# Windowed attention on one core: a step over a pair of patches, with the scores as 32x32 squares

### Which function is being tuned?

```python
qkv = (win @ qkv_w.T + qkv_b).reshape(-1, L, 3, HEADS, HD).transpose(2, 0, 3, 1, 4)
q, k, v = (qkv[0], qkv[1], qkv[2])
attn = jnp.einsum('bhld,bhmd->bhlm', q, k) * SCALE
bias = rpb_table[REL_IDX].reshape(L, L, HEADS).transpose(2, 0, 1)
attn = jax.nn.softmax(attn + bias[None], axis=-1)
out = jnp.einsum('bhlm,bhmd->bhld', attn, v).transpose(0, 2, 1, 3).reshape(-1, L, C)
out = out @ proj_w.T + proj_b
...
x_lpe = (conv2d(x, lpe_w, groups=C, pad=1) + lpe_b.reshape(1, C, 1, 1)) * lpe_scale * noise_mask
x_attn_img = x_attn.transpose(0, 3, 1, 2) + x_lpe
freq2 = dct2(x_attn_img)
gate = jax.nn.sigmoid(5.0 * (jnp.abs(freq2) - freq2.mean(axis=(2, 3), keepdims=True)))
y = batchnorm(conv2d(x + idct2(freq2 * gate), fr_w), bn2_g, bn2_b)
return jax.nn.gelu(y, approximate=False)
```

### Which lines change?

A step `G` now holds one pair of patches and four heads, so a strip has 8 steps. The last 16 queries of both patches and four heads share one chunk, which makes nine chunks per step in place of two times five. Each head's 128 x 144 scores are formed by four products of 32 queries each. q, k and the transposed probabilities have one buffer in place of two, the scores three in place of four, and the banks of PSUM are shared out anew. The diff, cut to its core (normalise is GpSimd's; of the four functions named step, the two shown first and second are ScalarE's and VectorE's, the last is TensorE's):

```diff
-LC = 5
-QN = 2 * L + 16
+LC = 2 * HG + 1
+FEW = L - 128
+QN = 2 * L + 64
...
-NT = NP * 4
+NT = NP * 2
...
-        k_sb = [carve("a", CT, 2 * L) for _ in range(2)]
-        v_sb = [carve("a", 2 * C + CT * HD) for _ in range(2)]
+        k_sb = carve("a", CT, 2 * L)
+        v_sb = [carve("a", 2 * C + 2 * CT * HD) for _ in range(2)]
         maskb = [carve("a", HS * W) for _ in range(2)]
-        mn = [carve("a", LC) for _ in range(4)]
-        den = [carve("a", LC) for _ in range(4)]
-        rden = [carve("a", LC) for _ in range(4)]
-        sp = [carve("a", LC, L) for _ in range(4)]
-        pt = [carve("a", HG + 1, L) for _ in range(2)]
-        rest = [carve("a", LC, 32) for _ in range(4)]
+        mn = [carve("a", LC) for _ in range(3)]
+        den = [carve("a", LC) for _ in range(3)]
+        rden = [carve("a", LC) for _ in range(3)]
+        pt = carve("a", 2, HG, L)
+        ptf = carve("a", L)
+        rest = [carve("a", 2, FEW) for _ in range(3)]
+        early = [carve("a", 2 * HG, FEW) for _ in range(3)]
...
-        q_sb = [carve("a", CT, QN) for _ in range(2)]
+        q_sb = carve("a", CT, QN)
...
-        psS = [ps[:, c % HG, L * (c // HG):L * (c // HG) + L] for c in range(LC)]
-        psT = ps[:, 4, :].rearrange("p (h q) -> p h q", h=HG)
-        psRow = 3
-        psTL = ps[:, 5, 0:128]
-        psTR = ps[:, 5, 128:128 + L]
-        psO = ps[:, 6, 0:L]
-        psM = 7
+        psS = [[ps[:, j, L * v:L * v + L] for v in range(2)] for j in range(HG)]
+        psTM = ps[:, 5, :].rearrange("p (h q) -> p h q", h=HG)
+        psTL = ps[:, 4, 0:128]
+        psTR = ps[:, 4, 128:128 + L]
+        psF = ps[:, 4, 128 + L:128 + 2 * L]
+        psO = [ps[:, bank, 0:L] for bank in (5, 6)]
+        psBoth = ps[:, 5:7, 0:L]
+        psRow, psTurn = 3, 4
...
+        chunk_order = [2 * j + v for j in (3, 2, 1, 0) for v in range(2)] + [2 * HG]
...
+        def few_row(j):
+
+            return 32 * (HG - 1 - j)
+
+        def pieces_of(G):
+
+            P = G // 2
+            if G % 2 == 0:
+                made = [("q", 1, P + 1), ("k", 1, P + 1), ("v", 0, P + 1)]
+            else:
+                made = [("q", 0, P + 2), ("k", 0, P + 2), ("v", 1, P + 1)]
+            return [m for m in made if 0 <= m[2] < NPAIR]
...
+                def normalise(X):
+
+                    g.wait_ge(S["rden_ready"], b * NG64 + X + 1)
+                    i = X % 3
+                    g.tensor_tensor(early[i], sp[i][:, 0:2 * HG, 0:FEW],
+                                    rden[i][:, 0:2 * HG].unsqueeze(2).broadcast_to([128, 2 * HG, FEW]),
+                                    ALU.mult).then_inc(S["norm_done"], 1)
+                    for w in range(2):
+                        last = g.tensor_scalar(rest[i][:, w, :], sp[i][:, 2 * HG, 0:FEW], rden[i][:, 2 * HG:LC],
+                                               side[:, w:w + 1], ALU.mult, ALU.mult)
+                    last.then_inc(S["norm_done"], 1)
+                    g.tensor_tensor(sp[i][:, :, FEW:L], sp[i][:, :, FEW:L],
+                                    rden[i].unsqueeze(2).broadcast_to([128, LC, 128]),
+                                    ALU.mult).then_inc(S["norm_done"], 1)
...
+                            act.activation(q_sb[:, part, 0:2 * L], ps[:, bank, 0:2 * L], ACT.Identity,
+                                           bias=nqb[:, part:part + 1], scale=-SCALE)
+                            few = q_sb[:, part, 2 * L:QN].rearrange("p (a q) -> p a q", q=FEW)[:, 0:4:3, :]
+                            o = act.activation(few, ps[:, bank, 0:2 * L].rearrange("p (v l) -> p v l", v=2)[:, :, 128:L],
+                                               ACT.Identity, bias=nqb[:, part:part + 1], scale=-SCALE)
...
+                def step(G):
+
+                    s, T = G // NT, G % NT
+                    made = pieces_of(G)
+                    X = G + 2 if G + 2 < NG64 else None
+                    if G:
+                        o_out(G - 1)
+                    if X is not None:
+                        exps(X, 0, 2)
+                    pt_out(G, 0)
+                    if X is not None:
+                        exps(X, 2, 5)
+                    for m in made[:1]:
+                        piece_out(m)
+                    pt_out(G, 1)
+                    if X is not None:
+                        exps(X, 5)
+                    for m in made[1:2]:
+                        piece_out(m)
+                    if s and turn_at(T) is not None:
+                        zt_out(b * NS + s - 1, turn_at(T), psTurn, s * WS - WS)
+                    for m in made[2:]:
+                        piece_out(m)
...
+                def scores_out(X):
+
+                    i = X % 3
+                    waits = [(S["scores"], b * NG64 + X + 1)]
+                    if X >= 3:
+                        waits.append((S["ptrans"], b * (2 * NG64) + 2 * (X - 3) + 2))
+                    if X >= 2:
+                        waits.append((S["few_ps"], b * NG64 + X - 1))
+                    wait_apart(v, *waits)
+                    for c in chunk_order:
+                        j, w = (HG, 0) if c == 2 * HG else (c // 2, c % 2)
+                        v.tensor_tensor_reduce(
+                            out=sp[i][:, c, :], in0=psF if j == HG else psS[j][w],
+                            in1=negbias[:, X % 2, j, :], scale=1.0, scalar=BIG, op0=ALU.add, op1=ALU.min,
...
+                def step(G):
+
+                    s, T = G // NT, G % NT
+                    lpe_step, z_sum = strip(s)
+                    if G + 1 < NG64:
+                        recip(G + 1)
+                    if G + 2 < NG64:
+                        scores_out(G + 2)
+                    pt_out(G)
+                    steps = steps_at(T, s == 0, s == NS - 1)
+                    for at in steps[:2]:
+                        lpe_step(*at)
+                    if s and project_at(T) is not None:
+                        z_sum(b * NS + s - 1, project_at(T), psRow, s - 1)
+                    for at in steps[2:]:
+                        lpe_step(*at)
...
+                def score(X):
+
+                    hg = X % 2
+                    for v in range(2):
                         for j in range(HG):
-                            last = mmul(psS[HG][32 * j:32 * j + 32],
-                                        q_sb[p % 2][32 * j:32 * j + 32, hg, L * v + 128:L * v + 160],
-                                        k_sb[p % 2][32 * j:32 * j + 32, hg, L * v:L * v + L])
-                        return last
-
-                    def score(t, sums=None, signal=True):
-
-                        p, v, hg = t // 4, t // 2 % 2, t % 2
+                            at = few_row(j)
+                            mmul(psF[at:at + 32], q_sb[32 * j:32 * j + 32, hg, 2 * L + 32 * v:2 * L + 32 * v + 32],
+                                 k_sb[32 * j:32 * j + 32, hg, L * v:L * v + L], start=v == 0, stop=v == 1)
+                    for v in range(2):
                         for j in range(HG):
-                            if j == psRow and sums is not None:
-                                pe.wait_ge(S["z_done"], sums)
-                            last = mmul(psS[j], q_sb[p % 2][32 * j:32 * j + 32, hg, L * v:L * v + 128],
-                                        k_sb[p % 2][32 * j:32 * j + 32, hg, L * v:L * v + L])
-                        if signal:
-                            last.then_inc(S["scores"], 1)
-
-                    def transposes(t):
-
-                        pe.wait_ge(S["norm_done"], n * 2 * NT + 2 * t + 2)
-                        if not head or t >= 1:
-                            pe.wait_ge(S["pt_a"], n * NT + t)
-                            pe.wait_ge(S["pt_d"], n * 2 * NT + 2 * t)
-                        nc.tensor.transpose(psTL, sp[t % 4][:, HG, L - 128:L], eye[:])
-                        nc.tensor.transpose(psTR[:, 0:128], rest[t % 4][:, 0:HG].rearrange("p h k -> p (h k)"), eye[:])
+                            for c in range(HG - 1, -1, -1):
+                                last = mmul(psS[j][v][32 * c:32 * c + 32],
+                                            q_sb[32 * j:32 * j + 32, hg, L * v + 32 * c:L * v + 32 * c + 32],
+                                            k_sb[32 * j:32 * j + 32, hg, L * v:L * v + L])
+                    last.then_inc(S["scores"], 1)
+
+                def transposes(G, v):
+
+                    for j in range(HG):
+                        last = nc.tensor.transpose(psTM[:, j, :], sp[G % 3][:, 2 * j + v, FEW:L], eye[:])
+                    last.then_inc(S["ptrans"], 1)
+
+                def side_transposes(G):
+
+                    nc.tensor.transpose(psTL, sp[G % 3][:, 2 * HG, FEW:L], eye[:])
+                    nc.tensor.transpose(psTR[:, 0:128], early[G % 3].rearrange("p c k -> p (c k)"), eye[:]).then_inc(S["prest"], 1)
+
+                def few_transposes(X):
+
+                    wait_apart(pe, (S["norm_done"], b * (3 * NG64) + 3 * X + 2))
+                    for j in range(HG):
```

(166 more changed lines are left out.)

567 lines of the change are left out of this document (231 added, 336 removed).

### What does the profiler show before the change?

The page is one execution under the profiler, slowest core; times in us unless marked ns, Lnnn a source line. Parts: engine busy times, 40 slices in busy tenths (PEclk is TensorE's granted clock), DMA queues, the critical chain, the costliest instruction groups (busy, mean ns, idle before and its releaser), DMA issues.

```text
span 8107.0 us, 244968 instructions
## 1 busy us (share of the span) xinstructions
PE 7526.3 (93%) x82482; PEld 5508.5 (68%) x82482; DVE 5176.4 (64%) x19138; ACT 5363.0 (66%) x17484; POOL 2786.5 (34%) x3673
## 2 busy tenths in 40 slices
PE   9999999999999999999999999999999999999910
PEld 8998666766676666766676667666776667666710
DVE  4555678468755886478746785687648864787410
ACT  5554787558864886488747785587648864887544
POOL 1111444224432443144323443244324431444200
PEclk9999999999999999999999999999999999999965
DMA  7553000120003000300021101201031003000199
GB/s 125 96 106 77 26 23 23 43 81 31 23 18 99 30 31 20 97 23 30 30 64 47 31 23 34 90 23 32 18 98 32 23 28 94 26 30 16 61 370 408
DMA packets 406185, 523.64 MB, mean 65 GB/s; under 512 B 252704, under 2 KB 355520, under 8 KB 388672
## 3 DMA queue, kind: packets, MB, share of 16 engines
q1 hardware_dynamic: 388864, 431.63, 18.3%
q0 software_dynamic: 16192, 77.49, 2.4%
HBM read 357.10 MB, written 151.95 MB: 63 GB/s over the span
## 4 chain that ended last, share of the span: by engine, by line
PE 91%; DMA 4%; DVE 2%; issue 2%; ACT 1%; SPq 0%; DVEq 0%; POOL 0%; POOLq 0%; ACTq 0%
PE ps L1072 80%; PE ps L1221 5%; DMA AH<-y_scratch 2%; PE ps L1276 2%; PE ps L1218 2%; DMA out<-AH 1%; PE ps L1219 1%; DVE work L868 0%; DVE work L979 0%; DVE xs L914 0%; ACT AH L760 0%; DVE work L776 0%; ACT work L620 0%; DVE work L883 0%; ACT AH L547 0%
## 5 line engine op out<-in xcount | busy, mean ns | idle before, releaser
L620 ACT ACTIVATE work<-work 128x144 f32<-128x144 f32 x5120 | 2042.7, 403 | 19.0 <-DVE work L868 9.9
L1072 PE MATMUL ps<-work 32*32 32x144 f32 (+3 forms) x32902 | 1640.6, 299 | 63.8 <-issue 38.0
L868 DVE CUSTOM_DVE_ANT_0 work<-ps,negbias 128x144 f32<-128x144 f32 x5120 | 1249.4, 303 | 469.0 <-issue 380.5
L914 DVE SCALAR_TENSOR_TENSOR work<-xs,lw,work 128x570 f32<-128x570 f32 (+1 forms) x1920 | 1524.1, 824 | 0.0
L483 POOL TENSOR_TENSOR work<-work 128x80 f32<-128x80 f32 x1024 | 571.7, 558 | 2574.1 <-DVE work L875 2567.2
L1072 PEld LDWEIGHTS ps<-work 32*32 32x32 f32 (+2 forms) x32902 | 901.2, 126 | 606.8 <-issue 539.4
L486 POOL TENSOR_TENSOR work<-work 128x640 f32<-128x640 f32 x1024 | 1295.7, 1265 | 0.0
L1072 PE MATMUL ps<-work,wqkv 128*128 128x288 f32 x4096 | 1271.8, 433 | 7.9 <-DVE work L868 6.4
L620 ACT ACTIVATION_READ_ACCUMULATOR work<-work 128x1 f32 x5120 | 972.8, 190 | 0.0
L1072 PEld LDWEIGHTS ps<-work,wqkv 128*128 128x128 f32 x4096 | 698.1, 190 | 284.2 <-ACT work L608 48.6
L1072 PE MATMUL ps<-dct,AH 96*96 96x97 f32 (+1 forms) x7168 | 779.4, 261 | 9.7 <-ACT AH L547 9.2
(11 more groups left out here) (139 smaller groups left out, 11288.9 us busy)
## 6 DMA issues: line engine op xcount, KB each, us to landing
work<-in_x SPq DMA_DIRECT2D x128, 576.0 KB, 5.2
xs<-in_x SPq DMA_DIRECT2D x64, 1152.0 KB, 5.7
AH<-in_x SPq DMA_DIRECT2D x192, 384.0 KB, 3.4
y_scratch<-AH SPq DMA_DIRECT2D x192, 384.0 KB, 2.6
AH<-y_scratch SPq DMA_DIRECT2D x64, 1152.0 KB, 23.8
out<-AH POOLq DMA_DIRECT2D x64, 1152.0 KB, 17.2
work<-mask_scratch SPq DMA_DIRECT2D x128, 288.0 KB, 3.4
xs<-in_x SPq DMA_DIRECT2D x112, 96.0 KB, 5.7
```

The costliest lines, as they stand in the source:

```text
L620: o = act.activation(sp[t % 4][:, c, :], sp[t % 4][:, c, :], ACT.Exp, scale=-1.0, bias=mn[t % 4][:, c:c + 1], accum_out=den[t % 4][:, c:c ...
L868: v.tensor_tensor_reduce(out=sp[t % 4][:, c, :], in0=psS[c], in1=negbias[:, t % 2, c, :], scale=1.0, scalar=BIG, op0=ALU.add, op1=ALU.min, ...
L914: v.scalar_tensor_tensor(dst[:, ct, :, w0:w1], xs[side][:, ct, y0 + dy:y0 + dy + HS, w0 + dx - 1:w1 + dx - 1], lw[:, ct, tap:tap + 1], dst ...
L1072: return nc.tensor.matmul(o, l, r, start=start, stop=stop)
```

### How fast was the old version?

| | before |
|---|---|
| time, median of 3 runs | 8108.19 us (8096.44 to 8109.67) |
| the profiled execution | 8108.67 us, span 8107.0 us |
| mean granted TensorE clock | 0.967 of full speed |
| TensorE products busy | 7526.3 us (93%), 82,482 records |
| TensorE weight loads busy | 5508.5 us (68%) |
| VectorE busy | 5176.4 us (64%) |
| ScalarE busy | 5363.0 us (66%) |
| GpSimd busy | 2786.5 us (34%) |
| chain of waits: TensorE's share | 91% of the span |

### Did it help?

Run time went down by 2.9%.

| | before | after |
|---|---|---|
| time, median | 8108.46 us (8096.44 to 8109.67, 4 runs) | 7869.37 us (7864.25 to 7877.93, 4 runs) |
| ratio, 95% interval | | 0.9709 (0.9693 to 0.9726) |
| the profiled execution, span | 8108.67, 8107.0 us | 7864.25, 7862.7 us |
| mean granted TensorE clock | 0.967 | 0.965 |

The change makes the kernel 239 us faster, 119 us less than forecast; the time lies inside the range.

A forecast was written before the change was run, and what follows sets the result against it. TensorE was taken to bound attention: 9.26 - 0.8 - 0.2 + 0.25, held up a little more by ScalarE's loop, gives 8.55 us per pair; 360 us saved over 512 pairs, so 7,750 us, range 7,480 to 8,090 in 8 cases of 10.

The forecast's parts named there:

- What bounds it: Attention: TensorE sets the pace, busy 99.3 of 100 us; a pair falls from 9.26 to 8.55 us.
- Small products: Value sums, small sums, scores and small transposes on TensorE: 2.25 us per pair where 3.04, 0.8 less; 15 ns per square.
- Whole transposes: Whole transposes on TensorE: ten per pair replace twelve, saving at most 0.3 us, taken as 0.2.
- The wait for ScalarE's copy: Second four whole transposes wait for ScalarE's 0.6 us copy: 0.8 us open without a projection, 0.25 on average given back.
- The loop through ScalarE: Before the next scores: ScalarE's work some 7.2 us, loop near 8.4 us per pair, holding TensorE up a little more.

### Why the prediction had the direction and the range right, and a saving half as large again as the measured one

The kernel holds a pair of patches in a step where it held one, and forms the scores in 32x32 squares. It was forecast at 7,750 us and took 7869.37; before it took 8108.46. Whole tiles are products with 128 rows and 128 or 96 columns of weights. Small products are the others of a step: the weighted sums of the values (128x32), the small sums, the scores and the small transposes (32x32 squares, or 32-row by 128-column strips). A pass is the way from whole tiles through these shapes and back.

**What bounds it: right.** TensorE was named as the pace-setter in attention, busy 99.3 us of 100. The pair was forecast to fall from 9.26 to 8.55 us. From the transpose of the shared chunk in an image's first step to that in its last, the traces show 580.0 us for 127 steps before (9.14 us a pair) and 538.2 us for 63 steps after (8.54). So the pair saved 0.60 us, where 0.71 was forecast. That these lie so close is partly luck, as errors cancel:

- *Small products, the step that failed.* The sum put them at 0.8 us less per pair, with 15 ns for each square record and 1.6 us for all 104. Measured in the inner strips (1 to 6 of an image's eight) is 3.05 us before and 2.91 after: 0.14 less. The 104 records took 2.30 us. The 80 records of the scores start 17.8 ns apart on average (16.4 in one step followed), near the estimate. But the 16 records of the small sums lie on only four squares and take 0.41 us, 0.19 us is a wait for ScalarE ahead of the scores, and the small transposes take 0.27 us in place of 0.17, though there are four and not eight. The 15 ns was carried to records that can't spread. Its starting point was off too: the 44 ns per record of before (1.06 us for 24) holds two changes of shape of 0.21 us each, and without them it is some 27 ns.
- *Whole tiles around them, a term that was missing.* Making q, k and v takes 0.24 us less per pair with the same products, and projection and turned rows 0.09 less. The whole-tile records next to the small shapes are the dear ones. Behind them, two records of a q or k product, which start 243 ns apart elsewhere, start 347 ns apart. Ahead of them, a record of a v product holds the next one back 309 ns in place of 216, and one that turns rows 203 in place of 109. A pair now goes through the small shapes once, not twice, and in half of the pairs the narrow products for the last rows of v (128x32 tiles) run straight into the sums of values, where before they had two changes of shape of their own.
- *Whole transposes: right.* 0.2 us less was forecast for ten in place of twelve, before the wait; two at 109 ns are 0.22. With the wait the saving is 0.16.
- *The wait for ScalarE's copy: right in kind and place.* It was put at 0.8 us in steps without a projection, 0.25 on average; TensorE's timeline shows 0.69 us idle ahead of such transposes. What exceeds their usual 109 ns in gaps over 250 ns is 0.21 us a pair, 0.14 more than before. In the first strip, which has no projections, it comes to 0.86 us where it was 0.25, and the pair there gets slower, 8.04 to 8.31 us.
- *The loop through ScalarE: right in kind.* It was to hold TensorE up a little; the gap in front of the scores is 2 ns in three steps of a strip, 0.21 to 0.23 us in four and 0.60 us in the last, 0.19 on average. The scores start 0.14 us behind ScalarE's copy of k in two steps of a strip and 0.10 us behind its copy of the turned rows in the other six. ScalarE's own work was put at 7.2 us a pair, where the parts named for it add up to 6.3; in one step of 8.24 us it was 6.5.
- *Between two images, not foreseen.* From the last transposes of one image to the first of the next it takes 294.6 us where it took 283.6. Half a pair, 4.3 us, is only where the cut falls, as the last step now holds two patches. The other 7 us make some 50 us in the kernel; TensorE stands idle there 16.1 us in place of 10.8. No run tested why.

**The main cause.** The gain is not from the squares. It comes from holding a pair: one pass from whole tiles through the small shapes and back per pair, where there were two, and two whole transposes fewer. With the pair and nine chunks kept and the scores put back as 32-row by 128-column strips, the kernel took 7780.38 us: the pairing with its ninth chunk is worth 328 us, and the squares cost 89 us of it. With squares alone in the kernel before, it took 8289.37 us; a semaphore that this kernel needed shows as a gap of 214 ns in a step, over 1,024 steps as much as the whole loss of 180 us, and no gain shows.

That a pass costs time was shown from three sides. A 144-column record in front of a change between small shapes, or back to whole tiles, holds the next one back 211 to 216 ns, where neighbours on free tiles start 7 ns apart. A one-column whole-tile product added per pair cost 77 us more between small shapes than beside them: 0.15 us for two changes, and near 0.3 by an estimate that adds back the 0.13 us wait for ScalarE that it hid. With the scores as strips and the small transposes moved ahead of them, which is one change of shape fewer and no product altered, the kernel fell by 48 us, from 7780.38 to 7732.12 us. The page "TensorEngine Tiling (Array Packing)" of the Trainium skill, section "Tiling Modes", says that a change of tiling mode, unlike a change of tile, drains the engine. The traces agree in that a change of shape holds the next record back those 211 ns and a change of tile alone 7; how far the engine is empty by then they don't show, as the profile models the ends of products.

What stays open is how the 328 us divide. With the sums of the two patches split again over two passes, three changes of shape more, the kernel with pairs and squares lost only 57 us (0.11 us a pair), where 0.35 to 0.5 us a pair was expected. The record starts show 0.55 us a pair more around the changes, but the wait of 0.19 us ahead of the scores was gone, and the scores started among the small sums and a little closer together, so that most of the price went into time that was lost anyway. By the record starts in the inner strips, the kernel with strips and pairs spends 0.81 us less per pair than the kernel before: 0.24 on q, k and v, 0.09 on projection and turned rows, 0.15 on the sums of values, 0.18 on the other small products and 0.16 on the whole transposes. The first four are the same work, but for four small transposes fewer, with fewer changes of shape around it: nine per pair before, five here, and three with squares. The last is the two transposes less the new wait. At the 48 us that one change was worth in the reordered kernel, four changes would be 193 us, and 0.16 us a pair for the transposes 82 us: an estimate of 275 of the 328. That is a reading of the traces; no run undid the ninth chunk by itself, nor the single buffers of q and k, nor the new banks. The lighter load of VectorE and ScalarE had little to give, as TensorE was already busy 99.3 us of 100.

### What carries over to other kernels?

Count changes of tile shape along TensorE's order, not only products: group all products of one shape, over two problems if the buffers allow, and put the shapes in an order with the fewest changes; holding a pair was worth 328 us here, two transposes fewer included, and a reordering alone 48 us more. Splitting 32-row strips into squares to avoid changes of shape pays only if the extra records are cheaper than the changes; 64 records at some 17 ns in place of 16 were not, though they avoided two. Price small products by the tiles that they can spread over, and look for a wait next to them before pricing them at all, since it may absorb part of what is added, as it did in two of the runs here.

### What did the runs show of the hardware that was not expected?

- Sixteen free squares don't give sixteen-fold overlap with 144 columns. Records on four squares start in bursts of four, a burst every 122 to 124 ns (31 ns a record), so that sixteen squares would give some 8 ns by an estimate; they settle near 16 to 17 ns. The same page of the Trainium skill, section "Performance Considerations", states an overhead of about 60 cycles per product; at 2.4 GHz that would be an estimated 25 ns. For records spread over many squares the measured 16.4 ns decides, and in a burst they start 7 ns apart.
- A whole-tile product of one column is not free: its two records held TensorE 0.26 us (beside) to 0.32 us (between) by the record starts, and cost 61 us over 512 pairs.
- Ordering two square products by a semaphore on the same engine, with squares alone in the kernel before, showed as a gap of 214 ns, about as much as a change of shape.
